# Self attention keys projected once instead of twice, with the second copy made by transfers

## The chip, the cores and the metric

The kernel runs on one core of a Trainium2 chip. The metric is the time of one execution on the device, in microseconds.

## The reference

The model is four layers of cross attention and feed-forward blocks on x of 32 sequences x 56 tokens x 128. The change is in the third feed-forward block, which begins with a self attention of its own: 16 query heads of 64, 4 key and value heads, rotary positions, a causal window, and one sink logit per head. Cut to what matters:

```python
h = _rmsnorm(x, attn_norm_w)
qkv = h @ qkv_w + qkv_b
q = qkv[..., :H * DH].reshape(Bx, Tx, H, DH).transpose(0, 2, 1, 3)
k = qkv[..., H * DH:H * DH + KV * DH].reshape(Bx, Tx, KV, DH).transpose(0, 2, 1, 3)
v = qkv[..., H * DH + KV * DH:].reshape(Bx, Tx, KV, DH).transpose(0, 2, 1, 3)
q = _apply_rope(q, sin, cos)
k = _apply_rope(k, sin, cos)
k = jnp.repeat(k, rep, axis=1)
v = jnp.repeat(v, rep, axis=1)
logits = jnp.einsum('bhqd,bhkd->bhqk', q, k) / math.sqrt(DH)
logits = jnp.where(mask, -jnp.inf, logits)
lse = jax.nn.logsumexp(logits, axis=-1, keepdims=True)
denom_log = jnp.logaddexp(lse, attn_sink.reshape(1, H, 1, 1))
attn = jnp.exp(logits - denom_log)
y = jnp.einsum('bhqk,bhkd->bhqd', attn, v)
x = x + (y @ proj_w + proj_b)
```

## The kernel before

Activations lie with the 128 features in the partitions and the 1792 tokens in the columns, in 4 blocks of 448 tokens (8 sequences). The program is a row of phases. Each is a block in which every engine has its own list of instructions, written by hand, with semaphores between the engines; a phase ends when all engines have met at a barrier that SyncE leads.

The function self_attention (L2295) handles half of the batch (16 sequences, 2 blocks) at a time, and runs three phases for each half: project (L2328), attend (L2407), add_out (L2571).

In project, the columns of the weights are cut into C = QC + KC chunks of 128: QC = 8 chunks of queries with two heads each, and KC = 4 chunks of keys, in which one key head stands twice, in rows 0 to 63 and again in rows 64 to 127. A step n (L2344, L2369 and L2397 on TensorE, VectorE and GpSimd) is one chunk for one block. TensorE makes the product with the weights (plain, L2349) and with the weights whose neighbouring columns are exchanged and negated (swapped, L2350). VectorE adds the bias and multiplies by cosine and sine (L2375), and GpSimd adds the two (L2404) into Q or into KD, the keys. TensorE may run two steps ahead, since every buffer there is double. The chunks are taken in order, queries first. After the steps come the value projections (L2357), which VectorE moves into VS (L2382). The exchanged weights ws are made once, ahead of the first step, by VectorE (L2365) and ScalarE (L2390).

In attend, a pass j is a pair of sequences with their 16 heads, in two groups f of eight. GpSimd stages the keys of a pair into MK (stage, L2428) with two copies (L2434), one per row half, so that a key head stands block diagonal and one product serves two query heads; two passes ahead. TensorE makes scores (L2453), VectorE takes the maximum and subtracts it (centre, L2535), ScalarE takes the exponentials (exps, L2504), VectorE sums and inverts (invert, L2547), GpSimd divides (divide, L2437), TensorE transposes (turn, L2469) and multiplies by the values (values, L2478), and ScalarE stores (store, L2516). GpSimd's list per pass is two divisions and then the staging of the pass two further on; TensorE's is two turns, the scores two passes on, and the values; ScalarE's is the exponentials of the next pass, two copies and the stores.

Of the kernel before, what the change touches and what calls it, by code (L numbers as in the profile page):

```python
# [14 lines left out]
P = 128  # L15
D = 128
B = 32
S = 56
N = B * S
TB = 448  # L20
# [2241 lines left out]
QH, KVH, DH = 16, 4, 64  # L2262
# [3 lines left out]
def attention_layout():  # L2266

    out, at = {}, 0
    for name, width in (("w", (QH * DH // P + KVH) * P), ("wv", KVH * DH), ("proj", QH * DH), ("swap", P), ("cos", S), ("sin", S),
                        ("b", QH * DH // P + KVH), ("bv", KVH * DH), ("sink", QH), ("proj_b", 1)):  # L2270
        out[name] = (at, width)
        at += width
    return out, at
# [21 lines left out]
def self_attention(nc, g, h0, pack, pack_loaded, tiles):  # L2295
# [2 lines left out]

    QC, KC, H = QH * DH // P, KVH, 64
    C = QC + KC
    NQ, NK = QH * DH, KVH * DH
    FW = QH // 2 * S
    PAIRS = B // 4
    HB = NBLK // 2
    scale = 1.0 / float(np.sqrt(np.float32(DH)))
    layout = attention_layout()[0]
    Q, KD, VS, MK, SM = tiles.Q, tiles.KD, tiles.VS, tiles.MK, tiles.SM

# [9 lines left out]
    with Phase(nc, "sa") as ph:  # L2320
# [7 lines left out]
        def project(half):  # L2328

            with Phase(nc, f"sap{half}") as pp:  # L2330
# [1 line left out]
                plain = [pp.ps(f"plain{i}", [P, BANK]) for i in range(2)]  # L2332
                swapped = [pp.ps(f"swapped{i}", [P, BANK]) for i in range(2)]
                vps = [pp.ps(f"v{i}", [P, 2, NK]) for i in range(2)]
                w_swapped, b_full, full, turned, summed, v_full, v_out = (
                    pp.sem(n) for n in ("w_swapped", "b_full", "full", "turned", "summed", "v_full", "v_out"))
                with nc.Block() as block:
                    @block.tensor
                    def _(pe):
                        if half == 0:  # L2340
                            pe.wait_ge(pack_loaded, 16)
                            nc.tensor.matmul(swapped[0][:, 0:C], swap, b, start=True, stop=True).then_inc(b_full, 1)
                            pe.wait_ge(w_swapped, 3)
                        for n in range(C * HB):  # L2344
                            c, blk = n // HB, half * HB + n % HB
                            x = g.HT[:, blk * TB:(blk + 1) * TB]
                            if n >= 2:
                                pe.wait_ge(turned, 2 * n - 2)
                            nc.tensor.matmul(plain[n % 2][:, 0:TB], w[:, c, :], x, start=True, stop=True).then_inc(full, 1)  # L2349
                            nc.tensor.matmul(swapped[n % 2][:, 0:TB], ws[:, c, :], x, start=True, stop=True).then_inc(full, 1)  # L2350
                        for n in range(B // 4):
                            if n >= 2:
                                pe.wait_ge(v_out, 2 * n - 2)
                            for t in range(2):
                                at = (half * B // 2 + 2 * n + t) * S
                                for h in range(2):
                                    last = nc.tensor.matmul(vps[n % 2][h * H:h * H + S, t, :], g.HT[:, at:at + S], wv, start=True, stop=True,  # L2357
                                                            tile_position=(0, h * H))
                            last.then_inc(v_full, 1)

                    @block.vector
                    def _(dve):
                        if half == 0:
                            dve.wait_ge(pack_loaded, 16)
                            nc.vector.tensor_copy(members(ws)[:, :, :, 1], members(w)[:, :, :, 0]).then_inc(w_swapped, 1)  # L2365
                            dve.wait_ge(b_full, 1)
                            nc.vector.tensor_copy(bs[:, :], swapped[0][:, 0:C]).then_inc(w_swapped, 1)
                            dve.wait_ge(w_swapped, 3)
                        for n in range(C * HB):  # L2369
                            c = n // HB  # L2370
                            if n >= 2:
                                dve.wait_ge(summed, n - 1)
                            for x, (ps, bias, table, dst) in enumerate(((plain, b, cos, t1), (swapped, bs, sin, t2))):
                                dve.wait_ge(full, 2 * n + x + 1)
                                nc.vector.scalar_tensor_tensor(dst[:, n % 2, :].rearrange("p (b s) -> p b s", s=S),  # L2375
                                                               ps[n % 2][:, 0:TB].rearrange("p (b s) -> p b s", s=S), bias[:, c:c + 1],
                                                               table.unsqueeze(1).to_broadcast([P, TB // S, S]), ALU.add, ALU.mult).then_inc(turned, 1)
                        for n in range(B // 4):
                            dve.wait_ge(v_full, n + 1)
                            for h in range(2):  # L2380
                                rows = slice(h * H, h * H + S)
                                nc.vector.tensor_tensor(VS[rows, 2 * n:2 * n + 2, :, h, :], vps[n % 2][rows, :, :].rearrange("p b (k d) -> p b k d", d=DH),  # L2382
                                                        bv[rows, :].rearrange("p (k d) -> p k d", d=DH).unsqueeze(1).to_broadcast([S, 2, KVH, DH]),
                                                        ALU.add).then_inc(v_out, 1)

                    @block.scalar
                    def _(act):
                        if half == 0:
                            act.wait_ge(pack_loaded, 16)
                            nc.scalar.activation(members(ws)[:, :, :, 0], members(w)[:, :, :, 1], ACT.Copy, scale=-1.0).then_inc(w_swapped, 1)  # L2390
                            nc.scalar.activation(identb[:, :], g.ident, ACT.Copy)
                            nc.scalar.activation(maskb[:, :, :], g.part("mask64").unsqueeze(1).to_broadcast([P, QH // 2, S]), ACT.Copy)
                            nc.scalar.activation(sink[:, :], part("sink"), ACT.Copy, scale=1.0 / scale)

                    @block.gpsimd
                    def _(pool):
                        for n in range(C * HB):  # L2397
                            c, blk = n // HB, n % HB
                            pool.wait_ge(turned, 2 * n + 2)
                            if c < QC:  # L2400
                                dst = Q[:, c, 8 * blk:8 * blk + 8, 0:S]
                            else:
                                dst = KD[:, c - QC, blk * TB:(blk + 1) * TB].rearrange("p (b s) -> p b s", s=S)
                            nc.gpsimd.tensor_tensor(dst, t1[:, n % 2, :].rearrange("p (b s) -> p b s", s=S),  # L2404
                                                    t2[:, n % 2, :].rearrange("p (b s) -> p b s", s=S), ALU.add).then_inc(summed, 1)

        def attend(half):  # L2407

            with Phase(nc, f"saa{half}") as pa:
# [15 lines left out]
                with nc.Block() as block:  # L2425
                    @block.gpsimd
                    def _(pool):
                        def stage(j):  # L2428
                            if j >= 2:
                                pool.wait_ge(s["scored"], 2 * (j - 1))  # L2430
                            for h in range(2):
                                rows = slice(h * H, (h + 1) * H)
                                keys = KD[rows, :, 2 * j * S:(2 * j + 2) * S].rearrange("p k (b s) -> p b k s", s=S)
                                nc.gpsimd.tensor_copy(MK[rows, j % 2, :, :, h, :], keys).then_inc(s["keys_staged"], 1)  # L2434
                            pool.wait_ge(s["keys_staged"], 2 * (j + 1))

                        def divide(j, f):  # L2437
                            pool.wait_ge(s["inverted"], 2 * j + f + 1)
# [13 lines left out]
                    def _(pe):  # L2452
                        def scores(j, f):  # L2453
                            if f == 0:
                                pe.wait_ge(s["keys_staged"], 2 * (j + 1))
                            if j >= 1:
                                pe.wait_ge(s["centred"], 2 * (j - 1) + f + 1)
                            bank = SC[f]
# [466 lines left out]
def laid_out(inputs):  # L2925
# [39 lines left out]
    for level in ("L1", "L2"):  # L2965
# [5 lines left out]
    swap[p ^ 1, p] = np.where(p % 2 == 0, -1.0, 1.0)  # L2971
    NQ, NK = QH * DH, KVH * DH
    w, b = inputs["L2_ffn_qkv_w"], inputs["L2_ffn_qkv_b"]
    k_w, k_b = w[:, NQ:NQ + NK].reshape(D, KVH, 1, DH), b[NQ:NQ + NK].reshape(KVH, 1, DH)
    attention = {
        "w": np.concatenate([w[:, 0:NQ], np.broadcast_to(k_w, (D, KVH, 2, DH)).reshape(D, KVH * P)], axis=1),
        "wv": w[:, NQ + NK:], "proj": inputs["L2_ffn_proj_w"].reshape(NQ // P, P, D).transpose(1, 0, 2).reshape(P, NQ),
        "swap": swap, "cos": np.cos(angle), "sin": np.sin(angle),
        "b": np.concatenate([b[0:NQ].reshape(NQ // P, P), np.broadcast_to(k_b, (KVH, 2, DH)).reshape(KVH, P)]).T,
        "bv": every_row(b[NQ + NK:]),  # L2980
        "sink": every_row(inputs["L2_ffn_attn_sink"]),
        "proj_b": inputs["L2_ffn_proj_b"][:, None],
# [60 lines left out]
```

## Time and profile before

| | us |
|---|---|
| median of 3 executions | 2066.21 |
| lowest and highest | 2065.88 and 2076.31 |
| profiled execution, its own time | 2066.11 |
| its span in the trace | 2064.3 |
| TensorE busy | 1881.3 (91%) |
| VectorE busy | 1106.0 (54%) |
| GpSimd busy | 902.3 (44%) |
| ScalarE busy | 730.1 (35%) |

The span runs from the first to the last instruction. A busy share is an average over many phases with different limits, so a phase has to be read by itself: self attention runs from about 1037 to 1276 us of the span. In the rows PE is TensorE, DVE VectorE, ACT ScalarE, POOL GpSimd and SP SyncE. Idle time of an engine stands in brackets behind an instruction, with what released it.

### The profile page before, as it was taken

To read this page: it belongs to the slowest core of one execution; us is meant where nothing else is said; L and a number is where in the kernel's file an instruction comes from. 1 tells how busy PE (TensorE), PEld (TensorE's weight loads), DVE (VectorE), ACT (ScalarE), POOL (GpSimd) and SP (SyncE) were. 2 spreads that over 40 slices of the span, in tenths; PEclk is the share of its full clock that TensorE was granted. 3 is DMA by queue.
4 is the path that set the end of the run, shared out by engine and by line. 5 is a ranking of instruction groups with operands and counts; after the bars stand their busy time and mean duration, and the time that the engine had idled before them with its cause. 6 is when DMAs were issued, how large, how long until landed. Compare 5 with 4: busy or idle time off the path is not lost. (4 is left out here: it accounts for less than half of the span.)

```text
span 2064.3 us, 30456 instructions
## 1 busy us (share of the span) xinstructions
PE 1881.3 (91%) x11378; PEld 1392.5 (67%) x11378; DVE 1106.0 (54%) x1929; ACT 730.1 (35%) x1492; POOL 902.3 (44%) x875
## 2 busy tenths in 40 slices
PE   4997998899789999979898988899998999999798
PEld 2777775888677777754546556677775666667676
DVE  2443332599437888857688584433333444434433
ACT  2443332688424444324304023233332322232332
POOL 0000662577205777633354441355552555442364
PEclk9998999999769999989999999899998999999899
DMA  8882211000010121100000000343432222211210
GB/s 322 340 356 68 98 42 42 1 0 0 7 29 36 67 66 35 34 19 1 35 0 2 0 1 17 120 151 134 148 134 106 90 90 90 67 54 62 95 50 18
DMA packets 49967, 156.28 MB, mean 76 GB/s; under 512 B 4423, under 2 KB 27060, under 8 KB 49188
## 3 DMA queue, kind: packets, MB, share of 16 engines
q1 hardware_dynamic: 49828, 154.44, 20.3%
q8 instruction: 86, 1.41, 0.3%
q14 instruction: 53, 0.43, 0.1%
HBM read 153.10 MB, written 1.32 MB: 75 GB/s over the span
## 5 line engine op out<-in xcount | busy, mean ns | idle before, releaser
L1967 POOL TENSOR_TENSOR f_sg<-f_sg,f_gate 128x448 f32<-128x448 f32 x256 | 300.5, 1174 | 368.6 <-ACT f_sg L1955 246.8
L1984 DVE TENSOR_TENSOR f_h<-f_sg,f_U 128x448 f32<-128x448 f32 x256 | 159.2, 622 | 326.6 <-POOL f_sg L1967 326.6
L1955 ACT ACTIVATE f_sg<-f_G 128x448 f32<-128x448 f32 x256 | 139.7, 546 | 342.3 <-PE f_G L1896 342.2
L2723 POOL TENSOR_SCALAR x_v<-x_v 125x512 f32<-125x512 f32 x96 | 139.9, 1486 | 143.8 <-DVE x_v L2870 143.8
L1894 PE MATMUL f_G<-f_xh,f_wh 128*128 128x448 f32 x256 | 181.3, 708 | 18.9 <-DVE f_xl L1978 18.9
L2111 ACT ACTIVATE f_sg<-f_zc,f1w_vec 128x448 f32<-128x448 f32 x128 | 85.9, 671 | 140.7 <-DVE f_zc L2126 140.3
L2870 DVE TENSOR_TENSOR x_v<-x_kv,x_bvb 125x512 f32<-125x512 f32 x96 | 66.4, 692 | 110.6 <-PE x_kv L2760 110.6
L2839 ACT ACTIVATE x_kT<-x_kv,pack 128x500 f32<-128x500 f32 x96 | 65.0, 677 | 159.9 <-PE x_kv L2749 158.2
L2078 PE MATMUL f_Y<-f_h,f1w_raw 128*128 128x448 f32 x256 | 117.3, 541 | 0.1
L1930 PE MATMUL f_Y<-f_h,f2h_raw 128*128 128x448 f32 x256 | 116.7, 538 | 0.4 <-DVE f_h L1984 0.4
L2126 DVE TENSOR_SCALAR f_zc<-f_G,f_low,f_high 128x448 f32<-128x448 f32 x128 | 94.6, 740 | 37.3 <-PE f_G L2033 35.7
L2190 POOL TENSOR_SCALAR f_h<-f_h 128x448 f32<-128x448 f32 x128 | 73.9, 579 | 77.7 <-DVE f_h L2134 77.2
L1895 PE MATMUL f_U<-f_xl,f_wh 128*128 128x448 f32 x256 | 95.2, 372 | 0.0
L1894 PE MATMUL f_U<-f_xh,f_wh 128*128 128x448 f32 x256 | 94.9, 371 | 0.0
L1896 PE MATMUL f_U<-f_xh,f_wl 128*128 128x448 f32 x256 | 94.7, 370 | 0.0
L1896 PE MATMUL f_G<-f_xh,f_wl 128*128 128x448 f32 x256 | 94.5, 369 | 0.0
L2031 PE MATMUL f_G<-f_xh,f_wh 128*128 128x448 f32 x128 | 90.6, 708 | 4.0 <-DVE f_xl L2036 4.0
L1895 PE MATMUL f_G<-f_xl,f_wh 128*128 128x448 f32 x256 | 94.2, 368 | 0.0
L1894 PEld LDWEIGHTS f_G<-f_xh,f_wh 128*128 128x128 f32 x256 | 49.3, 193 | 66.6 <-ACT f_sg L1955 36.7
L2749 PE MATMUL x_kv<-x_ctxT,pack 128*128 128x500 f32 x192 | 92.2, 591 | 1.0 <-PEq L2675 1.0
L1394 PE MATMUL x1fa_SC<-x1f_KB,x1f_QB 128*112 128x128 f32 x512 | 77.0, 287 | 14.9 <-POOL x1fa_SM L1149 7.5
L2760 PE MATMUL x_kv<-pack,x_ctxT 128*125 128x128 f32 x768 | 89.8, 274 | 0.0
(451 smaller groups left out, 4365.1 us busy)
## 6 DMA issues: line engine op xcount, KB each, us to landing
f_gate<-gates SPq DMA_DIRECT2D x56, 896.0 KB, 5.0
x_ctxT<-in_ctxT_dram SPq DMA_DIRECT2D x32, 1500.0 KB, 10.7
x_ctx<-in_ctx_rows_dram SPq DMA_DIRECT2D x16, 1536.0 KB, 9.8
f1w_raw<-in_L_ffn_W_dram SPq DMA_DIRECT2D x16, 256.0 KB, 2.9
f2h_raw<-in_L_ffn_W_up_dram SPq DMA_DIRECT2D x64, 64.0 KB, 1.9
f0w_raw<-in_L_ffn_W_dram SPq DMA_DIRECT2D x24, 128.0 KB, 2.2
f3w_WT<-in_f_weights_dram SPq DMA_DIRECT2D x2, 1536.0 KB, 7.8
x1f_cT<-in_cT_x1f_dram SPq DMA_DIRECT2D x1, 2048.0 KB, 8.1
```

The costliest lines, as they stand in the source:

```text
L1894: nc.tensor.matmul(out, high, xh[:, block(b)], start=True, stop=False, skip_group_check=True)
L1895: nc.tensor.matmul(out, high, xl[:, block(b)], start=False, stop=False, skip_group_check=True)
L1896: return nc.tensor.matmul(out, low, xh[:, block(b)], start=False, stop=True, skip_group_check=True)
L1930: nc.tensor.matmul(Y[b][:, 0:TB], chunk(2, e, c), h[:, n % HB, :], start=(e == 0 and c == 0), stop=(e == E - 1 and c == NH - 1)).then_inc( ...
L1955: nc.scalar.activation(sg[:, n % SB, :], G[n % 2][:, 0:TB], ACT.Silu).then_inc(s["silu_done"], 1)
L1967: nc.gpsimd.tensor_tensor(part, part, gate[:, e % GB, block(b)], ALU.mult).then_inc(s["gated"], 1)
L1984: nc.vector.tensor_tensor(h[:, n % HB, :], sg[:, n % SB, :], UP[n % 2][:, 0:TB], ALU.mult).then_inc(s["h_ready"], 1)
L2031: nc.tensor.matmul(out, whole, xh[:, e % 2, block(b)], start=True, stop=False, skip_group_check=True)
L2078: nc.tensor.matmul(Y[m % 2][:, 0:TB], W.chunk(2, e, c), h[:, n % HB, :], start=(c == 0), stop=(c == NH - 1)).then_inc(s["h_used"], 1)
L2126: nc.vector.tensor_scalar(zc[:, n % 2, :], G[n % 2][:, 0:TB], low[:, k, c:c + 1], high[:, k, c:c + 1], ALU.max, ALU.min).then_inc(s["g_cli ...
L2723: nc.gpsimd.tensor_scalar(vm, vm, 0.0, None, ALU.max).then_inc(s["vals_ready"], 1)
L2749: nc.tensor.matmul(kv[i % 3][:, 0:CH], w["k"], ctxT[:, j % RING, h, c * CH:(c + 1) * CH], start=True, stop=True).then_inc(s["keys_full"], 1)
```

## The change

The weights hold each key head once, so there are two chunks of keys with two heads each, as with the queries, and C is 10. The chunks of keys are projected first. KD keeps four slots: the adds on GpSimd write slots 0 and 2, and SyncE, after the last of these adds, copies rows 0 to 63 of those slots into rows 64 to 127 of slots 1 and 3 and the other way round. The staging for the attention takes rows 0 to 63 of all four slots in one copy, and rows 64 to 127 in two, since there the heads of two neighbouring slots stand exchanged.

```diff
-    QC, KC, H = QH * DH // P, KVH, 64
+    QC, KC, H = QH * DH // P, KVH // 2, 64
+    order = list(range(QC, C)) + list(range(QC))
...
+                    @block.sync
+                    def _(sp):
+                        slots = KD[:, :, :].rearrange("p (c x) n -> p c x n", x=2)
+                        sp.wait_ge(summed, KC * HB)
+                        for h in range(2):
+                            rows, other = slice(h * H, (h + 1) * H), slice((1 - h) * H, (2 - h) * H)
+                            sp.dma_start(slots[rows, :, 1, :], slots[other, :, 0, :]).then_inc(keys_moved, 16)
+                        sp.wait_ge(keys_moved, 32)
...
                         for n in range(C * HB):
-                            c, blk = n // HB, half * HB + n % HB
+                            c, blk = order[n // HB], half * HB + n % HB
...
-                                dst = KD[:, c - QC, blk * TB:(blk + 1) * TB].rearrange("p (b s) -> p b s", s=S)
+                                dst = KD[:, 2 * (c - QC), blk * TB:(blk + 1) * TB].rearrange("p (b s) -> p b s", s=S)
...
                         def stage(j):
-                            for h in range(2):
-                                rows = slice(h * H, (h + 1) * H)
-                                keys = KD[rows, :, 2 * j * S:(2 * j + 2) * S].rearrange("p k (b s) -> p b k s", s=S)
-                                nc.gpsimd.tensor_copy(MK[rows, j % 2, :, :, h, :], keys).then_inc(s["keys_staged"], 1)
-                            pool.wait_ge(s["keys_staged"], 2 * (j + 1))
+                            keys = KD[:, :, 2 * j * S:(2 * j + 2) * S].rearrange("p k (b s) -> p b k s", s=S)
+                            nc.gpsimd.tensor_copy(MK[0:H, j % 2, :, :, 0, :], keys[0:H, :, :, :]).then_inc(s["keys_staged"], 1)
+                            for x in range(2):
+                                nc.gpsimd.tensor_copy(MK[H:P, j % 2, :, x:KVH:2, 1, :], keys[H:P, :, 1 - x:KVH:2, :]).then_inc(s["keys_staged"], 1)
+                            pool.wait_ge(s["keys_staged"], 3 * (j + 1))
...
-        "w": np.concatenate([w[:, 0:NQ], np.broadcast_to(k_w, (D, KVH, 2, DH)).reshape(D, KVH * P)], axis=1),
+        "w": w[:, 0:NQ + NK],
```

On GpSimd, from the projections of the first half to the first passes of its attention, before (f2p_Q, f2p_KD and f2p_MK are the queries, keys and staged keys, sap_t the two products, f2p_SM the scores):

```order
L2404 TENSOR_TENSOR f2p_Q<-sap_t 128x8x56 x16
L2404 TENSOR_TENSOR f2p_KD<-sap_t 128x448 x8
L2337 UNCONDITIONAL_BRANCH
L49 ISA
L2426 UNCONDITIONAL_BRANCH
L2434 COPY f2p_MK<-f2p_KD 64x8x56 x4
L2440 TENSOR_TENSOR f2p_SM<-f2p_SM,saa_total 128x8x56 x2
L2434 COPY f2p_MK<-f2p_KD 64x8x56 x2
```

And the same place now:

```order
L2414 TENSOR_TENSOR f2p_KD<-sap_t 128x448 x4
L2414 TENSOR_TENSOR f2p_Q<-sap_t 128x8x56 x16
L2338 UNCONDITIONAL_BRANCH
L49 ISA
L2436 UNCONDITIONAL_BRANCH
L2442 COPY f2p_MK<-f2p_KD 64x8x56
L2444 COPY f2p_MK<-f2p_KD 64x4x56 x2
L2442 COPY f2p_MK<-f2p_KD 64x8x56
L2444 COPY f2p_MK<-f2p_KD 64x4x56 x2
L2450 TENSOR_TENSOR f2p_SM<-f2p_SM,saa_total 128x8x56 x2
L2442 COPY f2p_MK<-f2p_KD 64x8x56
L2444 COPY f2p_MK<-f2p_KD 64x4x56 x2
```

Four key adds stand ahead of the query adds where eight stood behind them, and every pair of staging copies has become three copies, of which two are half as wide.

On SyncE, from the load of the packed weights to the phase after the self attention:

```order
-L2619 DMA f2p_pack<-in_attention_pack_dram 128x3341
-L230 UNCONDITIONAL_BRANCH
-L231 UNCONDITIONAL_BRANCH
-L2626 DMA f2h_carry<-in_carry_dram 128x448
+L2629 DMA f2p_pack<-in_attention_pack_dram 128x3083
+L230 UNCONDITIONAL_BRANCH
+L2339 UNCONDITIONAL_BRANCH
+L2345 DMA f2p_KD<-f2p_KD 64x2x896 x2
+L2338 UNCONDITIONAL_BRANCH
+L2339 UNCONDITIONAL_BRANCH
+L2345 DMA f2p_KD<-f2p_KD 64x2x896 x2
+L2338 UNCONDITIONAL_BRANCH
```

SyncE had no instruction of its own between that load and the phase after; now it has two transfers within the key tile in each half.

## Rows read from the trace of the kernel before

**Rows 1.** Busy time by stretch: length, each engine's busy us, clock, DMA

```profile
core 0: us, PE busy (x) PEld busy (x) DVE busy (x) ACT busy (x) POOL busy (x), PEclk, DMA share, GB/s
...
1038.30:1074.60 36.30, 36.26 (x96) 18.16 (x96) 31.98 (x47) 0.76 (x3) 25.70 (x23) 1.00 0.00 1
1074.60:1087.30 12.70, 8.42 (x65) 3.75 (x64) 11.83 (x18) 0.00 (x0) 1.69 (x2) 1.00 0.00 0
...
1089.20:1093.60 4.40, 4.39 (x35) 3.08 (x35) 1.49 (x4) 0.64 (x3) 1.12 (x2) 0.50 0.01 2
```

**Rows 2.** In order of time, TensorE in a step: start, length, instruction

```profile
1054.98 0.92 PE L2349 MATMUL sap_plain<-HT,f2p_pack 128*128 128x448 f32 x2
...
1055.73 0.92 PE L2350 MATMUL sap_swapped<-HT,sa_ws 128*128 128x448 f32 x2
```

**Rows 3.** In order of time, GpSimd's first and last adds of both halves

```profile
1040.92 1.14 POOL L2404 TENSOR_TENSOR f2p_Q<-sap_t 128x448 f32<-128x448 f32 x1 [11.45 <-DVE sap_t L2375]
...
1075.49 1.15 POOL L2404 TENSOR_TENSOR f2p_KD<-sap_t 128x448 f32<-128x448 f32 x1 [0.35 <-DVE sap_t L2375]
...
1159.78 1.14 POOL L2404 TENSOR_TENSOR f2p_Q<-sap_t 128x448 f32<-128x448 f32 x1 [22.44 <-DVE sap_t L2375]
...
1194.35 1.16 POOL L2404 TENSOR_TENSOR f2p_KD<-sap_t 128x448 f32<-128x448 f32 x1 [0.35 <-DVE sap_t L2375]
```

**Rows 4.** In order of time, the exchanged weights and the first product

```profile
1037.38 0.91 ACT L2390 ACTIVATE sa_ws<-f2p_pack 128x768 f32<-128x768 f32 x1 [7.30 <-PEq L50]
...
1038.34 1.02 PE L2349 MATMUL sap_plain<-HT,f2p_pack 128*128 128x448 f32 x2 [0.58 <-ACT sa_ws L2390]
```

**Rows 5.** In order of time, the start of attention, first divisions of both halves

```profile
1087.98 2.41 POOL L2434 COPY f2p_MK<-f2p_KD 64x448 f32<-64x448 f32 x4 [11.34 <-SPq L2425]
...
1089.21 0.55 PE L2459 MATMUL saa_SC<-sa_maskb,sa_identb 128*128 128x448 bf16 x1 [3.72 <-POOL f2p_MK L2434]
...
1096.36 0.94 POOL L2440 TENSOR_TENSOR f2p_SM<-f2p_SM,saa_total 128x448 f32<-128x448 f32 x1 [5.97 <-DVE saa_total L2556]
...
1214.62 0.94 POOL L2440 TENSOR_TENSOR f2p_SM<-f2p_SM,saa_total 128x448 f32<-128x448 f32 x1 [5.38 <-DVE saa_total L2556]
```

**Rows 6.** Groups by shape, GpSimd's copies: busy us, mean ns, idle before

```profile
L2434 POOL COPY f2p_MK<-f2p_KD 64x448 f32<-64x448 f32 x32 | 17.8, 557 | 24.5 <-SPq L2425 22.7
...
L413 POOL COPY x_qs<-x_qkT 128x112 f32<-128x112 f32 x16 | 4.5, 283 | 0.0
...
L2197 POOL COPY f_acc<-f_t 128x448 f32<-128x448 f32 x4 | 2.2, 559 | 0.0
```

**Rows 7.** In order of time, one pass of the attention

```profile
1108.56 0.58 DVE L2540 TENSOR_REDUCE saa_top<-saa_SC 128x8 f32<-128x448 f32 x1
1108.73 0.94 POOL L2440 TENSOR_TENSOR f2p_SM<-f2p_SM,saa_total 128x448 f32<-128x448 f32 x1 [0.34 <-DVE saa_total L2556]
...
1109.18 0.50 DVE L2542 TENSOR_TENSOR saa_top<-saa_top,sa_sink 128x8 f32<-128x8 f32 x1
...
1109.73 1.17 POOL L2434 COPY f2p_MK<-f2p_KD 64x448 f32<-64x448 f32 x2
...
1110.38 0.58 ACT L2507 ACTIVATE f2p_SM<-f2p_SM 128x448 f32<-128x448 f32 x1
...
1110.95 0.36 PE L2459 MATMUL saa_SC<-sa_maskb,sa_identb 128*128 128x448 bf16 x1 [0.21 <-POOL f2p_MK L2434]
1110.99 0.17 DVE L2542 TENSOR_TENSOR saa_top<-saa_top,sa_sink 128x8 f32<-128x8 f32 x1
...
1111.80 0.61 DVE L2551 TENSOR_REDUCE saa_total<-f2p_SM 128x8 f32<-128x448 f32 x1
...
1114.11 0.58 DVE L2540 TENSOR_REDUCE saa_top<-saa_SC 128x8 f32<-128x448 f32 x1
```

**Rows 8.** DMA issues of the page: KB each, us to landing

```profile
f_gate<-gates SPq DMA_DIRECT2D x56, 896.0 KB, 5.0
...
f2h_raw<-in_L_ffn_W_up_dram SPq DMA_DIRECT2D x64, 64.0 KB, 1.9
```

More of the change, by code:

```diff
@@ L2268, in attention_layout @@
     out, at = {}, 0
-    for name, width in (("w", (QH * DH // P + KVH) * P), ("wv", KVH * DH), ("proj", QH * DH), ("swap", P), ("cos", S), ("sin", S),
-                        ("b", QH * DH // P + KVH), ("bv", KVH * DH), ("sink", QH), ("proj_b", 1)):
+    for name, width in (("w", (QH * DH // P + KVH // 2) * P), ("wv", KVH * DH), ("proj", QH * DH), ("swap", P), ("cos", S), ("sin", S),
+                        ("b", QH * DH // P + KVH // 2), ("bv", KVH * DH), ("sink", QH), ("proj_b", 1)):
         out[name] = (at, width)
@@ L2334, in project @@
                 vps = [pp.ps(f"v{i}", [P, 2, NK]) for i in range(2)]
-                w_swapped, b_full, full, turned, summed, v_full, v_out = (
-                    pp.sem(n) for n in ("w_swapped", "b_full", "full", "turned", "summed", "v_full", "v_out"))
+                w_swapped, b_full, full, turned, summed, v_full, v_out, keys_moved = (
+                    pp.sem(n) for n in ("w_swapped", "b_full", "full", "turned", "summed", "v_full", "v_out", "keys_moved"))
                 with nc.Block() as block:
+                    @block.sync
[6 more added lines that the diff above has]
+                        sp.wait_ge(keys_moved, 32)
                     @block.tensor
@@ L2369, in _ @@
                         for n in range(C * HB):
-                            c = n // HB
+                            c = order[n // HB]
                             if n >= 2:
@@ L2397, in _ @@
                         for n in range(C * HB):
-                            c, blk = n // HB, n % HB
+                            c, blk = order[n // HB], n % HB
                             pool.wait_ge(turned, 2 * n + 2)
@@ L2454, in scores @@
                             if f == 0:
-                                pe.wait_ge(s["keys_staged"], 2 * (j + 1))
+                                pe.wait_ge(s["keys_staged"], 3 * (j + 1))
                             if j >= 1:
@@ L2973, in laid_out @@
     w, b = inputs["L2_ffn_qkv_w"], inputs["L2_ffn_qkv_b"]
[L2974 removed]
     attention = {
[L2976 removed]
+        "w": w[:, 0:NQ + NK],
         "wv": w[:, NQ + NK:], "proj": inputs["L2_ffn_proj_w"].reshape(NQ // P, P, D).transpose(1, 0, 2).reshape(P, NQ),
         "swap": swap, "cos": np.cos(angle), "sin": np.sin(angle),
[L2979 removed]
+        "b": b[0:NQ + NK].reshape((NQ + NK) // P, P).T,
         "bv": every_row(b[NQ + NK:]),
```

## The prediction

> **What bounds the kernel now.** The change touches one stage of a long serial program, so I read that stage and not the totals of the page: first the busy times by stretch, then the order of instructions in time inside each, then the groups by shape. The program runs the self attention of the third feed-forward block twice, once for each half of the batch: projections, attention, output projection, with a barrier between. Nothing of the next phase starts before all engines have left the one before, so time cut from the critical engine of a phase comes off the total unless something later in that phase takes its place.
>
> In the projection stretch of the first half TensorE is busy 36.26 of 36.30 us at the full clock (PEclk 1.00), VectorE 31.98, GpSimd 25.70 [rows 1]. In the order of time a step, that is one chunk of 128 columns for one block of 448 tokens, is two fp32 products, which start 0.75 us apart without a gap [rows 2]. GpSimd adds the rotary halves once per step: 24 adds from 1040.92 to 1075.49 in the first half and 24 from 1159.78 to 1194.35 in the second [rows 3]. Both are 34.57 / 23 = 1.503 us per step, which is twice the 0.75 of TensorE. So TensorE bounds the steps, and a step taken away is worth 1.503 us. The value projections that follow are bounded by VectorE (11.83 busy of 12.70 us) [rows 1], and the change leaves them as they are.
>
> Attention is another matter. Its first scores wait 3.72 us until GpSimd's key staging ends [rows 5]. In the loop VectorE has no gaps: its maximum over the scores (L2540) starts at 1108.56 and again at 1114.11, and 5.55 us is one pass [rows 7]. GpSimd has idle time there but shares something with VectorE: the small maximum of L2542 takes 0.50 us when GpSimd's division runs (1108.73 + 0.94 = 1109.67, and L2542 ends at 1109.18 + 0.50 = 1109.68), and 0.17 us at 1110.99, after the copies are done [rows 7]. So a longer GpSimd operation can cost VectorE time.
>
> **What the change removes.** Keys go from four chunks (each key head twice, in both row halves) to two. Per half that is 2 chunks x 2 blocks = 4 steps, in all 8 x 1.503 = 12.02 us, all on TensorE's path. Each step goes with its two products, two VectorE multiplications and one GpSimd add, so no engine is left behind as the new bound of the steps. The order pieces ahead show 4 key adds where 8 were, first instead of last. The add that ends a half now writes queries and not keys; it lies under the value projections either way.
>
> The first product waits for ScalarE's negated copy of the weights, 0.91 us for 768 columns, and starts right behind it at 1038.34 [rows 4]. With 640 columns it saves between nothing (all fixed cost) and 0.91 x 128/768 = 0.15 us; I take 0.15, since GpSimd's copies too go with columns [rows 6]. This happens in the first half alone. The packed weights are also 132 KB smaller, but the first product is released by ScalarE and not by their load [rows 4]; that is worth nothing.
>
> **What it adds on SyncE.** SyncE gets a wait on the fourth key add, two transfers of 64 rows x 2 x 896 floats (459 KB each, 918 KB together) and a wait on both. Nothing else is queued on SyncE in this phase, and the DMA share of the stretch is 0.00 [rows 1]. All other engines wait for SyncE only at the barrier of the phase. The fourth add ends at about 1040.92 + 3 x 1.503 + 1.14 = 1046.6; the value projections end at about 1087.3 - 6.0 = 1081.3. So 34.7 us of projections cover the transfers. The trace has no transfer inside SBUF. The rows beside it are 896.0 KB in 5.0 us, from memory outside, and 64.0 KB in 1.9 us [rows 8]; scaled by bytes, 918 KB would take 5.1 us at the first rate, which is nearest in size, and 27 us at the second. Both lie under the cover, so I put the transfers at nothing. If the cover were gone they would cost their whole length, twice.
>
> **What it adds on GpSimd.** Staging a pair of sequences was two copies of 64 x 448 at 0.557 us with 0.06 us between, 1.17 us [rows 6, 7]. Now it is one of 448 and two of 224. No row has 224 columns. The nearest are 0.283 us for 112 columns and 0.557 to 0.559 us for 448, with 64 rows as with 128 [rows 6], so row count costs nothing. On the line between them 224 columns take 0.283 + 0.276/3 = 0.375 us. The stage becomes 0.557 + 2 x (0.06 + 0.375) = 1.43 us, 0.25 longer. The bounds are 0.07 longer (each small copy as cheap as 112 columns) and 0.62 longer (each as dear as 448). A gain is excluded: two copies of 112 columns already cost more than one of 448. I take 0.25, since the two rows are 2 apart in size from it on either side and the page's copies of this engine go with columns.
>
> Where does it fall? At the start of attention, once per half, the first scores wait for the first stage [rows 5]: 2 x 0.25 = 0.50 us on the path. The second stage, queued right behind, is needed four microseconds later. In the loop there are 6 stages per half, 12 in all. Behind a stage TensorE waits with the next scores (0.21 us at 1110.95), and behind those stand the weighted sums of the values and ScalarE's stores, then the exponentials of the next pass. A pass follows this chain with room: the exponential that starts at 1110.38 ends at 1110.96, and VectorE's sum that needs it starts only at 1111.80 [rows 7]. A shift of 0.25 fits in 0.84. The second way in is VectorE's small maximum at 1110.99: it has two inputs in SBUF, and if a copy holds it up as the division does, it ends about 0.01 us after the last copy. That copy now ends at 1109.73 + 1.17 + 0.25 = 1111.15, and the maximum ended at 1111.16 without being held [rows 7]. So the hold costs 0 to 0.01 us a pass; I put 0.1 us for 12 passes. With the dear bound the copy ends at 1111.52 and each pass loses 0.37 us, 4.4 us in all.
>
> What the row shows is the division's hold alone; the copies before end 0.09 us ahead of the maximum, so no row tells whether a copy holds it too. The Trainium skill ("SBUF — State Buffer", section "SBUF: two separate sides") says of VectorE with two SBUF inputs and a GpSimd operation that reads SBUF that whichever starts first has the shared pair of ports for its whole instruction. By that the copies would hold the maximum as well, which is the first rival below; if only two-input operations did it, the sum would be 0.1 us better.
>
> **The sum.** Off: 12.02 + 0.15 = 12.17. On: 0.50 + 0.10 = 0.60. Net 11.57 us. The profiled execution took 2066.11 us by its own time (span 2064.3), 0.1 below the median of 2066.21, so the two can stand for each other: 2066.1 - 11.6 = 2054.5 us.
>
> One term has no row of its own: TensorE's clock. At the start of attention the first half ran 1089.20 to 1093.60 at PEclk 0.50, behind TensorE's idle time; and GpSimd waited 5.97 us for its first division in the first half, 5.38 in the second [rows 1, 5]. Such a difference of 0.6 us can come or go in either half when everything moves by 6 and 12 us: 1.2 us either way.
>
> **The rivals.** First, the small copies are dear, and hold VectorE's maximum in each pass. For it: the added copy ends exactly where the maximum runs. Against it: GpSimd's copies go with columns. At the bound it costs 1.24 + 4.4 = 5.7 us instead of 0.6, net 6.5: 2059.6 us, no difference by half a per cent.
>
> Second, the chain through staging, scores, values and stores is the bound of a pass after all, and each of 12 passes grows by 0.25. For it: ScalarE starts the exponential at 1110.38 without idle time [rows 7], right behind its store. Against it: the 0.84 us of room. Net 12.17 - 0.5 - 3.0 = 8.7: 2057.4 us.
>
> Third, slower than before: the transfers outlast the projections, so that SyncE comes last to the barrier. It decides from 34.7 us on, and outweighs the gain from 34.7 + 5.8 = 40.5 us, a rate of 23 GB/s. If each pair took 50 us, it would cost 2 x (50 - 40.5) = 19 us more than before: 2085 us. For it: no row of such a transfer. Against it: even the 64 KB row moves 34 GB/s.
>
> That the change does not do what it says is excluded by the order: the removed steps are gone from TensorE, VectorE and GpSimd alike.
>
> **How the numbers follow.** Forecast 0.62 at 2054.5 (with the clock, 2053.3 to 2055.7); first rival 0.17 (2055.5 to 2059.6); second 0.10 (2057.4); third 0.04; 0.07 for clock effects beyond these, half on either side. The cheap bound with a favourable clock gives 12.17 - 0.14 + 1.2 = 13.2 off, 2052.9; I begin the range a little below at 2052.6, and end it at 2059.6. Half a per cent, about what a measurement of this kernel tells from no change, is 10.3 us, or 2055.8. Faster by more: nearly all of the forecast (0.58), some of the first rival (0.05) and 0.04 of the clock, 0.67. Within: 0.28. Slower: 0.05, the third rival and little else.
>
> **What would show it.** In the changed profile the projection steps should still be 1.503 us apart, 20 of them in each half, with TensorE without gaps. The transfers should land within 10 us of the fourth key add, with SyncE idle afterwards. The copies of 224 columns should take 0.35 to 0.40 us. The first scores should wait 0.25 us longer, and the passes should stay at 5.55 us, with L2542's counterpart at 0.17 behind the copies. I am wrong if passes grow by 0.1 us or more, if the steps are no longer bounded by TensorE, or if SyncE is the last at the barrier after the projections.

## The result, and the profile after

| | before | after |
|---|---|---|
| median, us | 2069.08 (10 executions) | 2058.76 (10 executions) |
| lowest and highest | 2064.68 and 2076.31 | 2054.18 and 2063.08 |
| profiled execution, own time | 2066.11 | 2058.58 |
| its span | 2064.3 | 2056.4 |
| the changed stage in it | 239.08 | 226.96 |

The ratio of after to before is 0.9952, with a 95% interval of 0.9939 to 0.9965, or 9.9 us less (7 to 13). The forecast of 11.6 us less is a ratio of 0.9944 and lies in that interval; the median lies in the predicted range, towards its far end. The interval leaves out 1, so there is a gain. Whether it is more than half a per cent, to which the prediction gave 0.67, stays open: 0.48% was measured, and the interval runs from 0.35 to 0.61%.

The stage runs from ScalarE's weights copy [rows 4] to the first load of the phase after. It lost 12.12 us. The rest of the program has the same instructions in both kernels, but for the narrower load of the packed weights, and took 1825.2 us before and 1829.4 after, so the total has to be read with care; the run of before a second time, below, says how far such a difference goes.

In order of time, the weights copy, the adds on GpSimd (first and last of each half), and the first pair of transfers, as in [rows 3, 4]:

```profile
1040.39 0.79 ACT L2400 ACTIVATE sa_ws<-f2p_pack 128x640 f32<-128x640 f32 x1 [7.30 <-PEq L50]
...
1041.23 1.02 PE L2359 MATMUL sap_plain<-HT,f2p_pack 128*128 128x448 f32 x2 [0.46 <-ACT sa_ws L2400]
...
1043.81 1.14 POOL L2414 TENSOR_TENSOR f2p_KD<-sap_t 128x448 f32<-128x448 f32 x1 [11.34 <-DVE sap_t L2385]
...
1048.32 1.16 POOL L2414 TENSOR_TENSOR f2p_KD<-sap_t 128x448 f32<-128x448 f32 x1 [0.34 <-DVE sap_t L2385]
...
1049.50 1.36 SPq L2345 DMA_DIRECT2D f2p_KD<-f2p_KD  x2
...
1072.37 1.14 POOL L2414 TENSOR_TENSOR f2p_Q<-sap_t 128x448 f32<-128x448 f32 x1 [0.36 <-DVE sap_t L2385]
...
1156.73 1.16 POOL L2414 TENSOR_TENSOR f2p_KD<-sap_t 128x448 f32<-128x448 f32 x1 [22.39 <-DVE sap_t L2385]
...
1185.29 1.14 POOL L2414 TENSOR_TENSOR f2p_Q<-sap_t 128x448 f32<-128x448 f32 x1 [0.37 <-DVE sap_t L2385]
```

There are 20 adds in each half, and 28.56 / 19 = 1.503 us is still one step. The weights copy went from 0.91 to 0.79 us. SyncE issues the transfers 0.02 us after the fourth key add ends (1048.32 + 1.16).

```profile
1199.30:1203.70 4.40, 4.34 (x34) 3.04 (x34) 1.49 (x4) 0.52 (x2) 1.26 (x4) 0.50 0.01 4
1246.35:1249.35 3.00, 2.88 (x24) 2.65 (x24) 0.92 (x3) 1.84 (x5) 1.67 (x2) 1.00 0.02 5
1041.20:1072.60 31.40, 31.37 (x90) 15.85 (x92) 27.32 (x40) 0.75 (x3) 21.97 (x20) 1.00 0.13 30
```

TensorE is busy 31.37 of 31.40 us with the DMA share at 0.13, as it was 36.26 of 36.30 without transfers. The same two places of before, for their clocks:

```profile
1208.00:1212.40 4.40, 4.25 (x37) 2.81 (x39) 1.95 (x5) 0.53 (x2) 1.12 (x3) 0.64 0.00 0
1255.46:1258.46 3.00, 3.00 (x16) 2.70 (x15) 0.00 (x0) 1.58 (x4) 0.73 (x1) 0.51 0.00 0
```

What became of the transfers, by the DMA issues of the stage (KB each, us to landing, as in [rows 8]) and by SyncE's waits in the second half (us, times, longest):

```profile
f2p_KD<-f2p_KD SPq DMA_DIRECT2D x4, 448.0 KB, 4.9
```

```profile
SPq L2338 <- PEq L2338: 28.4, 1, 28.4
...
SPq L2338 <- DMA f2p_KD<-f2p_KD: 5.1, 1, 5.1
```

They land 4.9 us after issue in the median, the first of a pair after 4.2 to 4.3 us and the second after 5.6, and the second half's SyncE then waits 28.4 us for the others at the barrier. The copies by shape, as in [rows 6]:

```profile
L2444 POOL COPY f2p_MK<-f2p_KD 64x224 f32<-64x224 f32 x32 | 11.1, 376 | 0.9
...
L2442 POOL COPY f2p_MK<-f2p_KD 64x448 f32<-64x448 f32 x16 | 8.8, 552 | 23.8 <-SPq L2435 22.9
```

The start of attention in order of time, as in [rows 5], with the first division of both halves:

```profile
1084.84 0.55 POOL L2442 COPY f2p_MK<-f2p_KD 64x448 f32<-64x448 f32 x1 [11.33 <-SPq L2435]
1085.45 0.69 POOL L2444 COPY f2p_MK<-f2p_KD 64x224 f32<-64x224 f32 x2
...
1086.20 0.55 PE L2469 MATMUL saa_SC<-sa_maskb,sa_identb 128*128 128x448 bf16 x1 [3.84 <-POOL f2p_MK L2444]
...
1093.35 0.94 POOL L2450 TENSOR_TENSOR f2p_SM<-f2p_SM,saa_total 128x448 f32<-128x448 f32 x1 [5.84 <-DVE saa_total L2566]
...
1198.00 0.55 POOL L2442 COPY f2p_MK<-f2p_KD 64x448 f32<-64x448 f32 x1 [11.58 <-SPq L2435]
...
1206.52 0.94 POOL L2450 TENSOR_TENSOR f2p_SM<-f2p_SM,saa_total 128x448 f32<-128x448 f32 x1 [5.84 <-DVE saa_total L2566]
```

A small copy is recorded with 0.376 us, yet two of them end 0.69 us after the first begins: they overlap by 0.06. From the start of staging to the first scores it is 1.36 us, where it was 1.23 [rows 5]. One pass, as in [rows 7]:

```profile
1100.01 0.58 DVE L2550 TENSOR_REDUCE saa_top<-saa_SC 128x8 f32<-128x448 f32 x1
...
1101.17 0.55 POOL L2442 COPY f2p_MK<-f2p_KD 64x448 f32<-64x448 f32 x1
...
1101.78 0.70 POOL L2444 COPY f2p_MK<-f2p_KD 64x224 f32<-64x224 f32 x2
...
1102.43 0.17 DVE L2552 TENSOR_TENSOR saa_top<-saa_top,sa_sink 128x8 f32<-128x8 f32 x1
...
1102.54 0.36 PE L2469 MATMUL saa_SC<-sa_maskb,sa_identb 128*128 128x448 bf16 x1 [0.21 <-POOL f2p_MK L2444]
...
1105.56 0.58 DVE L2550 TENSOR_REDUCE saa_top<-saa_SC 128x8 f32<-128x448 f32 x1
```

The pass is 5.55 us still. The copies end at 1102.48, inside the small maximum (1102.43 to 1102.60), which takes its 0.17 us. All passes but one read like this; the second of the second half takes 6.40 us:

```profile
1210.45 1.61 PE L2474 MATMUL saa_SC<-f2p_MK,f2p_Q 128*64 128x112 f32 x16
...
1212.07 0.94 POOL L2450 TENSOR_TENSOR f2p_SM<-f2p_SM,saa_total 128x448 f32<-128x448 f32 x1 [1.97 <-DVE saa_total L2566]
...
1217.26 0.62 DVE L2561 TENSOR_REDUCE saa_total<-f2p_SM 128x8 f32<-128x448 f32 x1 [0.76 <-ACT f2p_SM L2517]
...
1218.47 0.94 POOL L2450 TENSOR_TENSOR f2p_SM<-f2p_SM,saa_total 128x448 f32<-128x448 f32 x1 [2.82 <-DVE saa_total L2566]
```

The scores take 1.61 us there and 0.99 at the full clock, and VectorE waits 0.76 us for the exponentials. The granted clock between these two divisions was 0.84. Before, the same pass took 6.13 us, at 0.90.

### The profile page after: what moved, and what is told of

It reads as the page before. It is cut to its first block and busy times, and to the rows that moved or that the text cites. A ratio compares the mean times of both kernels' runs of the same rounds, so it can differ in the third digit from the quotient of the medians.

```text
span 2056.4 us, 30382 instructions
## 1 busy us (share of the span) xinstructions
PE 1872.1 (91%) x11346; PEld 1386.5 (67%) x11346; DVE 1096.6 (53%) x1913; ACT 729.9 (35%) x1492; POOL 895.6 (44%) x883
## 6 DMA issues: line engine op xcount, KB each, us to landing
f_gate<-gates SPq DMA_DIRECT2D x56, 896.0 KB, 4.8
```

## The experiments

The pieces of the stage, in us, by start times in the trace: "steps" from the weights copy, or from the end of the first half's attention, to the first value addition; "values" from there to the first staging copy; "attention" from there to the first output addition, and in the second half to the load of the phase after.

| kernel | steps 1 | values 1 | attention 1 | output 1, steps 2 | values 2 | attention 2, output 2 | stage |
|---|---|---|---|---|---|---|---|
| before | 38.36 | 12.24 | 61.85 | 44.78 | 12.23 | 69.62 | 239.08 |
| changed | 32.23 | 12.22 | 61.95 | 38.75 | 12.46 | 69.35 | 226.96 |
| e3 steps alone, first | 33.93 | 12.23 | 62.98 | 38.76 | 12.23 | 69.85 | 229.98 |
| e9 steps alone, again | 32.25 | 12.23 | 61.91 | 38.77 | 12.23 | 70.00 | 227.39 |
| e4 third copy alone | 38.36 | 12.24 | 62.05 | 44.78 | 12.23 | 70.08 | 239.74 |
| e5 one copy more | 32.24 | 12.22 | 63.74 | 38.76 | 12.46 | 71.96 | 231.38 |
| e6 two copies | 32.24 | 12.22 | 61.91 | 38.75 | 12.46 | 68.37 | 225.95 |
| e1 keys last | 32.23 | 12.22 | 61.98 | 38.76 | 12.46 | 69.29 | 226.94 |
| e2 uncovered | 32.24 | 18.79 | 62.02 | 38.76 | 19.00 | 70.00 | 240.81 |
| e7 sinks in PSUM | 32.25 | 12.22 | 57.01 | 38.76 | 12.46 | 65.10 | 217.80 |
| e8 before again | 38.36 | 12.24 | 61.85 | 44.78 | 12.23 | 69.69 | 239.15 |

**Before, a second time (e8).** The kernel is that of before, without an edit.

> The kernel before, unchanged, for a second profile. Theory (the spread of the totals lies outside the changed stage, in TensorE's clock): the stage takes 239.1 us within 1.2, while the time outside it, 1825.2 us in the first profile, may differ by up to 8 us. Rival (the stage itself varies): the stage differs by 2 us or more.

Its stage took 239.15 us, within 0.1 of the first profile. Its time was 2069.11 us, and what lies outside the stage took 2067.3 - 239.15 = 1828.1 us where it was 1825.2. Its weights copy started at 1040.81, and at 1037.38 in the first profile; in the first 260 us TensorE's granted clock was 0.93 against 0.95. So the code outside the stage moves by microseconds from one execution to the next, and the stage is the sharper measure here. Over the eleven profiles, what lies outside took 1824.6 to 1833.8 us, and kernels without the change (1825.2, 1828.1, 1832.5) lie among those with it. The expected cause, TensorE's clock, fits but was not tested: among 40 executions of before, the 16 at a mean clock of 0.949 or more have a median span of 2065.4 us, the 13 at 0.946 or less 2071.1.

**The steps alone (e3, and again as e9).** The changed kernel without transfers and with the two wide staging copies of before:

```diff
-                        for h in range(2):
-                            rows, other = slice(h * H, (h + 1) * H), slice((1 - h) * H, (2 - h) * H)
-                            sp.dma_start(slots[rows, :, 1, :], slots[other, :, 0, :]).then_inc(keys_moved, 16)
...
+                            for h in range(2):
+                                nc.gpsimd.tensor_copy(MK[rows, j % 2, :, :, h, :], keys).then_inc(s["keys_staged"], 1)
```

> Keys projected once and first, but without the transfers and with the two staging copies of the kernel before. It leaves out the second copy of the keys: key slots 1 and 3 hold zeros, so the scores are not those of the reference. The stage is measured from the copy of the exchanged weights to the first load of the phase after: 239.08 us before, 226.96 changed. Theory (the eight removed steps are the whole gain, the transfers cost nothing, the third staging copy costs 0.13 us once per half): 226.7 us, within the 0.6 us per half that the clock moves. Rival (transfers or the third copy take time in the passes): the stage is shorter than the changed kernel's by 1.5 us or more, 225.4 us or less.

The first profile missed the forecast: 2061.53 us median, ratio 0.9959 (0.9939 to 0.9979), and a stage of 229.98 us. Its first products, in order of time and in their stretch, account for 1.7 us of it:

```profile
1047.29 1.67 PE L2351 MATMUL sap_plain<-HT,f2p_pack 128*128 128x448 f32 x2 [0.45 <-ACT sa_ws L2392]
...
1052.10 0.92 PE L2351 MATMUL sap_plain<-HT,f2p_pack 128*128 128x448 f32 x2
```

```profile
1046.00:1050.00 4.00, 3.07 (x6) 1.62 (x7) 1.26 (x3) 1.56 (x4) 0.00 (x0) 0.69 0.01 2
```

The first products ran in a stretch with a granted clock of 0.69, and the first took 1.67 us instead of 0.92 to 1.02. Its first steps took 33.93 us instead of 32.23. Another 1.07 us lie behind the last division of the first half, where the clock was 0.81. The same kernel was therefore profiled again:

> The same as the kernel with the removed steps alone (keys once and first, no transfers, two staging copies; key slots 1 and 3 hold zeros, so the second copy of the keys is left out), for a second profile, since the first had its first two steps at the low clock. Theory: with the steps at the full clock the projections of the first half take 32.2 us from the weights copy to the values, and the stage 226.7 us, within 0.6 per half. Rival: the projections stay at 33.9 us, and something in this kernel other than the clock delays them.

Now the steps took 32.25 us and the stage 227.39, at 2054.10 us in its one execution. The first half's end took 13.48 us, at a clock of 0.89, where the first profile had 14.55. The steps alone make the stage 11.69 us shorter than before, nearly the whole gain of 12.12. The 0.43 us between goes with the clock: the changed kernel's end ran at 1.00 (19.93 us from the last division to the phase after, against 21.57 at 0.94), and its slow pass cost 0.85. Without these two it is 0.43 - 1.64 + 0.85 = -0.36, that is 0.36 us longer than the steps alone: 0.14 at the second half's first staging and 0.23 at its barrier.

**The third copy alone (e4).** Before, with its second staging copy cut in two:

```diff
-                                nc.gpsimd.tensor_copy(MK[rows, j % 2, :, :, h, :], keys).then_inc(s["keys_staged"], 1)
+                            for x in range(2):
+                                nc.gpsimd.tensor_copy(MK[H:P, j % 2, :, x:KVH:2, 1, :], keys[H:P, :, x:KVH:2, :]).then_inc(s["keys_staged"], 1)
```

> The kernel before with its second staging copy split into two of 224 columns, and nothing else. Theory: a stage takes 1.31 us instead of 1.17, the first scores of each half wait 0.13 us longer, passes stay at 5.55 us, and the stage takes 239.3 us. Rival (a copy of GpSimd holds VectorE's small maximum, or the chain over staging and scores sets the pass): passes of 5.6 us or more, and a stage of 240 us or more.

The stage took 239.74 us, at 2074.03 us in its one execution. That lies between the forecast of 239.3 and the rival's 240, so the passes have to decide: all took 5.55 us, and in the loop the third copy costs nothing. The profile to compare it with is e8's, which has no slow pass either; against it the stage is 0.59 us longer. The first divisions come 0.13 and 0.14 us later, as the longer staging asks for. The other 0.3 us lie behind the last divisions, 0.07 in the first half and 0.25 in the second, where no copy of this kind is left; no run tells why.

**One copy more (e5).** A fourth copy of 224 columns behind the third, into a tile that nobody reads:

```diff
+                            nc.gpsimd.tensor_copy(spare[H:P, :, :, :], keys[H:P, :, 0:KVH:2, :]).then_inc(s["keys_staged"], 1)
```

> The changed kernel with one more GpSimd copy of 224 columns into an unused tile at the end of each staging, so that the copies of a pass end about 0.23 us after the place where VectorE's small maximum ended. Theory of the hold (a copy shuts out a VectorE operation with two inputs in SBUF as the division does): the maximum ends with the copies and takes 0.4 us instead of 0.17, passes 5.79 us, and the stage grows by 12 x 0.24 + 2 x 0.35 = 3.6 us to 230.5. Rival (only the division shuts it out): the maximum stays at 0.17, passes at 5.55, and the stage grows by the two starts alone, 0.7 us, to 227.7. If the chain over scores, values and stores set the pass, it would be 5.9 us with the maximum at 0.17.

In order of time, the last copies of a pass and VectorE's small maximum:

```profile
1105.74 0.69 POOL L2445 COPY f2p_MK<-f2p_KD 64x224 f32<-64x224 f32 x2
...
1106.38 0.38 POOL L2446 COPY saa_spare<-f2p_KD 64x224 f32<-64x224 f32 x1
...
1106.40 0.37 DVE L2554 TENSOR_TENSOR saa_top<-saa_top,sa_sink 128x8 f32<-128x8 f32 x1
```

The copy ends at 1106.76 and the maximum, now 0.37 us long instead of 0.17, at 1106.77. It is 0.37 or 0.38 us long in all 12 passes with such a copy. So a copy, which has one input, holds VectorE's two-input operation as the division does. The passes take 5.75 us, and the stage 231.38, which is 5.43 more than e6's below, where no pass is slow. Of that, 12 passes by 0.2 make 2.4; one pass in each half, of 6.51 and 6.46 us, makes 1.5; and the end, 21.15 us to the phase after against 19.94, makes 1.2; the first divisions make the other 0.35. The two long passes ran at a clock of 0.85 and 0.80. The Trainium skill ("SBUF — State Buffer", section "SBUF: two separate sides") gives the rule that the one of the two that starts first has the shared ports until it ends; by that the maximum, which starts 0.02 us behind the copy, waits, and 0.37 us with a common end agrees.

**Two copies as before, from five slots (e6).** The transfers write slots 0, 2 and 4 around the projected ones, 1 and 3, so that both row halves take four neighbouring slots in one copy:

```diff
+                            to = 2 - 2 * h
+                            sp.dma_start(KD[rows, to:to + 3:2, :], KD[other, 1:4:2, :]).then_inc(keys_moved, 16)
...
+                                keys = KD[rows, 1 - h:KVH + 1 - h, 2 * j * S:(2 * j + 2) * S].rearrange("p k (b s) -> p b k s", s=S)
```

> The changed kernel with five key slots instead of four: projections go into slots 1 and 3, the transfers into slots 0 and 2 (rows 64 to 127) and 2 and 4 (rows 0 to 63), so each row half stages its four heads in one copy again. Theory: stages of 1.17 us, passes of 5.55 us, the stage 0.26 us shorter than the changed kernel's, 226.7 us; total as the changed kernel's, 0.995 of before. Rival (the third copy costs in each pass): 12 x 0.13 = 1.6 us shorter, 225.4 us.

The median was 2062.05 us, the ratio to before 0.9956 (0.9938 to 0.9975), which can't be told from the changed kernel's. Its stage took 225.95 us; it had no pass at the low clock. That is 1.01 less than the changed kernel's, of which 0.85 is the slow pass; 0.16 us are left for the third copy, which rules out the rival's 0.13 in each of 12 passes.

**Keys last (e1).** The order of before, so that only the value projections cover the transfers:

```diff
-    order = list(range(QC, C)) + list(range(QC))
+    order = list(range(C))
-                        sp.wait_ge(summed, KC * HB)
+                        sp.wait_ge(summed, C * HB)
```

> The changed kernel with the key chunks projected last again, so that the transfers start when the steps end and have only the value projections (12.2 us) above them. Theory (a pair of transfers lands about 6 us after its first issue, which fits): the stage stays at 227.0 us, as with keys first. Rival (keys first is needed for the cover): SyncE is last at the barrier, and the stage grows by what sticks out, by 1 us or more per half, 229 us or more.

The median was 2058.99 us, the ratio 0.9956 (0.9940 to 0.9973), the stage 226.94. SyncE's waits in the first half show the room that is left:

```profile
SPq L2338 <- DMA f2p_KD<-f2p_KD: 5.0, 1, 5.0
SPq L2338 <- PEq L2338: 4.3, 1, 4.3
```

Keys first is not what hides the transfers; the values alone hide them with 4.3 us to spare.

**No cover (e2).** SyncE waits for the last value addition as well:

```diff
+                        sp.wait_ge(summed, C * HB)
+                        sp.wait_ge(v_out, B // 2)
```

> The changed kernel with its transfers held back until the value projections have ended, so that nothing covers them: the price of a pair of transfers by itself. Theory (two issues of 0.6 us and 4.9 us from an issue to the landing): 6.2 us per half on the path, the stage 226.96 + 12.4 = 239.4 us, and the whole gain is gone. Rival (part of it still hides behind the barrier): 2 us or more less, 237 us.

The median was 2073.49 us, the ratio 1.0016 (0.9997 to 1.0034): the whole gain is gone. The start of attention in order of time:

```profile
1087.30 1.36 SPq L2346 DMA_DIRECT2D f2p_KD<-f2p_KD  x2
...
1095.87 0.56 PE L2470 MATMUL saa_SC<-sa_maskb,sa_identb 128*128 128x448 bf16 x1 [10.40 <-POOL f2p_MK L2445]
```

Each half pays 18.79 - 12.22 = 6.57 and 19.00 - 12.46 = 6.54 us, about the 1.36 of issuing and the 5.0 of waiting. That is the price the cover saves. The first pair lands 6.36 us after its first issue, and 6.35 in the changed kernel, so the projections beside it do not slow it.

**The sinks out of the way (e7).** If the hold costs VectorE 0.33 us under each division, an input that doesn't lie in SBUF should end it. On top of e6 the sinks and the sums of the exponentials go into a bank of PSUM:

```diff
-        sink = ph.sb("sink", [P, QH])
+        small = ph.ps("small", [P, BANK])
+        sink, partial = small[:, 0:QH], small[:, QH:3 * QH].rearrange("p (k h) -> p k h", k=2)
...
-                            sums = total[:, k, heads_of(f)]
+                            sums = partial[:, k, heads_of(f)]
```

> The five-slot kernel with the sinks and the sums of the exponentials in a PSUM bank, so that VectorE's small maximum and its small sum each have only one input in SBUF. In every pass these two wait 0.33 and 0.42 us for the end of a division. Theory of the hold (it comes from two inputs in SBUF): both take about 0.2 us, VectorE no longer sets the pass, and the chain over division, staging, scores, values, stores and exponentials does, which closes over two passes and had 0.7 us of room: passes of 5.2 us, 14 gaps of 0.35, the stage 221 us where the five-slot kernel had 225.95, total 0.993 of before. Rival (the division holds VectorE whatever it reads): both small operations keep 0.5 and 0.59 us, passes 5.55, stage 226.

The median was 2050.19 us and the ratio 0.9902 (0.9886 to 0.9918), the fastest kernel here. One pass in order of time:

```profile
1106.26 1.83 POOL L2451 TENSOR_TENSOR f2p_SM<-f2p_SM,saa_total 128x448 f32<-128x448 f32 x2 [2.02 <-DVE saa_total L2567]
1106.63 0.17 DVE L2565 TENSOR_TENSOR sa_small<-sa_small,saa_es 128x8 f32<-128x8 f32 x1
...
1107.58 0.16 DVE L2553 TENSOR_TENSOR saa_top<-saa_top,sa_small 128x8 f32<-128x8 f32 x1
...
1110.19 0.63 DVE L2562 TENSOR_REDUCE sa_small<-f2p_SM 128x8 f32<-128x448 f32 x1 [0.25 <-ACT f2p_SM L2518]
...
1111.42 1.83 POOL L2451 TENSOR_TENSOR f2p_SM<-f2p_SM,saa_total 128x448 f32<-128x448 f32 x2 [2.10 <-DVE saa_total L2567]
```

Under the divisions the small operations take 0.16 and 0.17 us, where the maximum took 0.50 [rows 7]. The divisions stand 1111.42 - 1106.26 = 5.16 us apart, and VectorE has a new wait, 0.25 us for ScalarE's exponentials. The stage took 217.80 us, 8.15 less than e6 and 3 below the forecast of 221. From its first to its last division each half is 3.5 us shorter (36.55 against 40.06 in the first), both at the full clock: the passes gain 0.39 each, and the first two, of 4.80 and 5.08 us, more. That makes 7.0. The other 1.2 lie behind the last divisions, where the first half ran at a clock of 1.00 instead of 0.91; they go with the clock and not with the hold.

## Why the prediction came out as it did, and where it was off

| term | expected, us | measured in the profiles, us |
|---|---|---|
| eight steps | -12.02 | -12.04 |
| weights copy | -0.15 | -0.12 |
| first staging, both halves | +0.50 | +0.26 |
| hold of the maximum | +0.10 | 0 |
| transfers | 0 | 0 |
| barrier of the second half | not in the sum | +0.23 |
| clock | 0, 1.2 either way | -0.40 |
| around the span | not in the sum | +0.4 |

**The steps** were worth what they were said to be: 6.13 + 6.03 = 12.16 us less in the projections, of which 0.12 is the weights copy. They stayed 1.503 us apart, bounded by TensorE.

**The staging term was mis-sized.** A copy of 224 columns takes 0.376 us as worked out, but the prediction laid two of them end to end with 0.06 us between; they overlap by 0.06 instead. The first scores come 1.36 - 1.23 = 0.13 us later per half, not 0.25. With a fourth copy it is the same: 1106.38 begins before 1105.74 + 0.69 = 1106.43.

**The hold costs nothing, and only just.** The prediction put the end of the copies 0.01 us ahead of an unheld maximum's end; it is 1102.48 against 1102.60. The first rival's mechanism is real (e5), but its price is not reached: a copy of 224 columns took 0.376 us, and not the 0.557 of one of 448.

**The second rival**, a pass bounded by the chain from staging to the exponentials, fails at the full clock: passes take 5.55 us here and in e4. Where the clock is down, passes are longer, and VectorE waits there for the exponentials (0.76 us in the rows above), as this rival has it: the one slow pass takes 6.40 and 6.35 us with three copies (changed kernel, e1) and 6.13 and 6.22 with two (before, e3). But the clock was 0.84 in the first two and 0.90 and 0.88 in the others, so the third copy's share in the difference is not shown.

**The transfers** were free beside the projections, as predicted, landing 5 us after issue with TensorE undisturbed. The prediction counted 34.7 us of cover; the 12.2 us of the values would do (e1). Uncovered they take the gain (e2), which is the third rival's mechanism at 6.5 us a half.

**The clock term** was named with its bound and moved both ways. The second half's attention started at 0.50 where it was 0.64, and its first division came 8.52 us after staging began instead of 7.78, 0.61 more beyond the copies; the slow pass cost 0.27 more; and the last pass ran at 1.00 where it was 0.51, so that the time from the last division to the next phase fell from 21.21 to 19.93 us, 1.28 less.

**What the sum lacked.** The second half's values take 12.46 us in every kernel whose transfers are covered and 12.23 without them (before, e3, e4, e8, e9): 0.23 us at the barrier, while the first half has none. The trace shows on which engine it lies. Each phase closes with a second barrier (L50), ahead of which every engine has a short instruction, its drain. Here are SyncE's in the second half, of the changed kernel and of e9 (shortest, median and longest in ns, here of a single one, then its start in us):

```profile
L50 SPq DRAIN  x1: 117/117/117, 1197.7 to 1197.7; - x1
```

```profile
L50 SPq DRAIN  x1: 7/7/7, 1197.3 to 1197.3; - x1
```

In the changed kernel GpSimd's drain starts at 1197.48 and SyncE's at 1197.65, so SyncE comes last to this barrier; in e9 it starts at 1197.30, ahead of GpSimd's 1197.45. "SyncE is the last at the barrier" was one of the prediction's signs of being wrong. At the barrier where the transfers are waited for it does not hold, with 28.4 us to spare; at the one behind it holds, for 0.23 us. Why SyncE is late there, and only in the second half, stays open.

Also, own time less span is 1.75 to 1.87 us in every execution with the packed weights of before, and 2.1 to 2.5 in all with the narrower ones, e3 and e9 without transfers among them. What lies there the trace doesn't show.

**The absolute time.** The stage went down by 12.12 us, and the profiled total by 2066.11 - 2058.58 = 7.53. Of the difference 4.2 us lie outside the stage, in code that did not change, and 0.4 around the span. The prediction took 2066.11 us as the start, which was low: ten executions of before have their median at 2069.08. The step that failed is the one that let one execution stand for the kernel: it was 3.0 us off, where the terms of the stage, -11.57 against -12.12, were 0.6 off. From 2069.1 the same sum would have given 2057.5, and 2058.76 was measured. That the median still lies in the range is in part luck: it is above the forecast's own 2053.3 to 2055.7, in the stretch that was there for the first rival, whose cost did not come. The medians fell by 10.3 us, 1.8 less than the stage; 0.4 of that lies around the span, and the other 1.4 is within the interval of 7 to 13.

## What to carry to other kernels

Price a removed step by the engine that bounds its stretch, and look for cover where the transfer is needed: here a pair of transfers asked for about 6.5 us of other work between its source and its first reader (e2), and 12.2 us were more than enough (e1). When a change of half a per cent sits in one stage, measure that stage between two fixed events, since the unchanged rest can move by more than the change. Before adding to one engine's list, look at which operations of a neighbour grow while it works: the rows that bounded this change's cost (0.50 us for an operation of 0.17) also pointed at a gain more than half as large as the change's own (7.0 us between the divisions, e7).

## What the runs showed of the hardware

- A GpSimd copy with one input holds a VectorE operation with two inputs in SBUF until it ends (0.37 us instead of 0.17, e5). With one of the two inputs in PSUM the hold is gone, under the two-input division too (0.16 us instead of 0.50, e7), and with it 7.0 us between the divisions of both halves.
- Two small GpSimd copies in a row end 0.69 us after the first begins, though each is recorded with 0.376 us; a price taken as length plus gap came out too high.
- A transfer of 448 KB inside SBUF lands in 4.9 us beside projections that keep TensorE busy 31.37 of 31.40 us. A pair of them lands 6.35 us after the first issue there and 6.36 with nothing beside it (e2): no slowing of either is seen. One transfer of 896.0 KB from memory took 5.0 [rows 8].
